# GpSimd's one-input products become two-input products, and VectorE's carry copy becomes an add of zeros in PSUM

## The chip, the cores and the metric

The kernel runs on one core of a Trainium2 chip. A core has five engines that work side by side and meet at semaphores: TensorE (PE, with its weight loads PEld), VectorE (DVE), ScalarE (ACT), GpSimd (POOL) and SyncE (SP), which here only issues DMA transfers. They share a memory of 128 partitions (SBUF); TensorE writes to a second one, PSUM, of eight banks, which VectorE and ScalarE read. The metric is the device time of one execution in microseconds.

## The reference, cut to what matters

A token sequence of 2048 positions passes two Mamba blocks with 16 states per channel, an attention-like Mamba block with 64 states, and a feed-forward block with expert choice and attention. The change lies in the selective scan of the three Mamba blocks:

```python
deltaA = jnp.exp(delta[..., None] * A)
dBu = delta[..., None] * Bm[:, :, None, :] * u[..., None]
# h[t] = deltaA[t] * h[t-1] + dBu[t], for each channel and state
y = jnp.einsum('bldn,bln->bld', h, Cm)
return y + u * D
```

There are 384 channels; `Bm` and `Cm` depend on the position and the state, `delta` and `u` on the position and the channel.

## The kernel before

Everything stays in SBUF. The blocks are numbered k = 0, 1, 2. Each is cut into four chunks of 512 positions (c). Two states form a pair, so a chunk has 8, 8 or 32 pairs (192 pair steps in all), and the 128 partitions hold 64 channels for each of the two states. The 384 channels are thus six units per pair (`UNITS`). One pair step is:

1. *B products.* `dtu_t` holds delta times u with positions on the partitions, in blocks of 128. For each of the four blocks b of a chunk and each of the two states m, the 384 channels of `dtu_t` are multiplied by one value per partition, a column of `b_t`, and written to `bu_t` in six rows of 64. That is eight products per pair. ScalarE makes six (L641, `ACT_PARTS = 6`), GpSimd the last two (L474, in `times_b`).
2. *Turning.* TensorE transposes `bu_t` into PSUM banks 3 to 6, four transposes per unit (L1194), so positions lie along the free dimension.
3. *Decay.* ScalarE makes exp(delta * A) for each unit (L665) in a ring of four slots.
4. *Scan.* VectorE runs one scan of 512 positions per unit (L888), from the decay in SBUF and the turned products in PSUM, with `state` as the first value in all chunks but the first. Results go to `h_slot`.
5. *Carry.* After a chunk's scan, the last value of each of the six units has to be kept for the next chunk. `carry` (L868) copies these six numbers per partition from `h_slot` to `state`. VectorE issues it right behind the first scan of the following pair; there are 144, as the last chunk of a block needs none.
6. *C products.* GpSimd multiplies two units at a time by the row of C (L495, three per pair, 1024 elements each), in place.
7. *Sum.* TensorE adds the states up in PSUM banks 0 to 2 with the matrix `fold` (L1178). After a chunk, VectorE multiplies the sum by the gate in `take_y` (L858).

The order is written out by hand. GpSimd's, per pair: C product 0, C product 1, the two B products for the pair two steps on, C product 2. TensorE's: for each j of three, the transposes of two units of this pair and then the sum of C product j of the pair before, for which it waits on `s_hc`. VectorE waits for the transposes (`s_bu`) and the decay (`s_a`), and TensorE for all eight B products of a pair (`s_prod_act`, `s_prod_pool`). Ahead of the chunks of a block GpSimd makes the first four of its B products. SyncE loads the C rows into `c_row` when L495 has released them (L403).

Ahead of the scan of a block, `dtu_t` is filled through PSUM (L634 by ScalarE, L863 by VectorE), and `b_t` through banks 6 and 7 by ScalarE (semaphore `s_bt`). Bank 7 is used again in the output projection of the block.

Of the kernel before, what the change touches and what calls it, by code (L numbers as in the profile page):

```python
# [16 lines left out]
ALU = mybir.AluOpType  # L17
# [3 lines left out]
P = 128  # L21
# [5 lines left out]
NJ = DI // P  # L27
CK = 512
# [11 lines left out]
UNITS = 2 * NJ  # L40
D64 = 64
# [26 lines left out]
def build(nc, x, emb, norm_w, w_in, conv_w, conv_b, x_proj, dt_w, dt_b, a_log, d_skip, w_out, ffn, consts, out):  # L68


    with ExitStack() as ctx:
        def sb(name, shape, dt=F32):
            return ctx.enter_context(nc.sbuf_tensor(name, shape, dt))

        def sem(name):
            return ctx.enter_context(nc.semaphore(name))


        bank = ctx.enter_context(nc.psum_tensor("bank", [P, 8, CK], F32))
# [18 lines left out]
        state = sb("state", [P, ATT_N // 2, UNITS])  # L98
# [39 lines left out]
        h_slot = region[:, 0:HW].rearrange("p (g h t) -> p g h t", g=H_GROUPS, h=2)  # L138
        bu_t = delta.rearrange("p j t -> p (j t)").rearrange("p (s b u n d) -> p s b u n d", s=2, b=CK // P, u=UNITS, n=2)
        dtu_t = scratch[:, 0:NJ * L].rearrange("p (b u d) -> p b u d", b=L // P, u=UNITS)  # L140
        d_rep = [spare[:, 0:NJ * L // 2].rearrange("p (u t) -> p u t", u=UNITS),
                 scratch[:, NJ * L:NJ * L + NJ * L // 2].rearrange("p (u t) -> p u t", u=UNITS)]
        b_t = spare[:, NJ * L // 2:NJ * L // 2 + L // P * ATT_N]
# [101 lines left out]
        s_bt = sem("s_bt")  # L245
# [4 lines left out]
        s_prod_pool = sem("s_prod_pool")  # L250
# [3 lines left out]
        s_carry = sem("s_carry")  # L254
# [59 lines left out]
        def ck(c):  # L314
            return slice(c * CK, (c + 1) * CK)
# [4 lines left out]
        def load_k(eng, g):  # L320

            eng.dma_start(k_stack[g % 2][0:KR], qk_dram[1, HG * g:HG * g + HG].rearrange("h r t -> r h t")).then_inc(f_kload[g], 16)

        def load_q(eng, g, c):

            eng.dma_start(q_stack[0:KR, q_cols(c, 0, HG * CK)].rearrange("r (h t) -> r h t", h=HG),  # L326
                          qk_dram[0, HG * g:HG * g + HG, :, ck(c)].rearrange("h r t -> r h t")).then_inc(f_qload[c] if g else f_qfirst[c], 16)
# [124 lines left out]
        @block.gpsimd  # L452
        def _(pool):
            pool.wait_ge(s_idx_ok, 2)
            for b in range(L // P):
                pool.indirect_dma_start(tok_rows[:, b, :], None, emb,
                                        bass.IndirectOffsetOnAxis(idx[:, b:b + 1], 0)).then_inc(s_rows[b * P // CK], 16)
            for k in range(NB):
                pairs = PAIRS_OF[k]

                for c in range(2):
                    pool.wait_ge(s_exp, NC * k + c + 1)
                    pool.tensor_tensor(delta[:, :, ck(c)], delta[:, :, ck(c)], soft[:, c], ALU.add).then_inc(s_relu_exp, 1)  # L463
                for c in range(NC):
                    pool.wait_ge(s_delta, NC * k + c + 1)
                    pool.tensor_tensor(dtu[:, :, ck(c)], delta[:, :, ck(c)], u[:, :, ck(c)], ALU.mult).then_inc(s_dtu, 1)

                def times_b(s, i, c):

                    if c == 2 and i + s == 0:  # L470
                        pool.wait_ge(s_dt_dve, 8 * (k + 1))
                    for e in range(ACT_PARTS, 8):
                        b, m = e // 2, e % 2
                        pool.tensor_scalar(bu_t[:, i, b, :, m, :], dtu_t[:, 4 * c + b],  # L474
                                           b_t[:, bass.ds(s * 2 + ((4 * c + b) * 2 * pairs + 2 * i + m), 1)], None,
                                           ALU.mult).then_inc(s_prod_pool, 1)

                pool.wait_ge(s_dtu, NC * (k + 1))
                pool.wait_ge(s_d_store, 32 * (k + 1))
                for c in range(2):  # L480
                    pool.wait_ge(s_rep[c], 96 * k + 64)
                pool.wait_ge(s_bt, k + 1)
                pool.wait_ge(s_dt_act, 8 * (k + 1))
                for i in range(2):
                    times_b(0, i, 0)
                for c in range(NC):
                    base = PAIR0[k] + c * pairs

                    def scan_pool(s, end):
                        for i in range(2):  # L490
                            pool.wait_ge(s_c_bc[i], s * 16 + 16 * (base + 2))
                            for j in range(NJ):
                                group = h_slot[:, NJ * i + j]
                                pool.wait_ge(s_scan, s * UNITS + (UNITS * (base + i) + 2 * j + 2))
                                pool.tensor_tensor(group[:, :, 0:CK], group[:, :, 1:CK + 1],  # L495
                                                   c_row[:, i, :].unsqueeze(1).broadcast_to([P, 2, CK]), ALU.mult).then_inc(s_hc, 1)
                                if j == 1 and (end != "last" or c + 1 < NC):
                                    pool.wait_ge(s_bu, s * UNITS + UNITS * (base + i + 1))
                                    if end == "last":
                                        times_b(0, i, c + 1)  # L500
                                    else:
                                        times_b(s + 2, i, c)
                    for s in range(0, pairs, 2):
                        scan_pool(s, "first" if s == 0 else "last" if s == pairs - 2 else "")


            pool.wait_ge(s_resid, NC * (NB + 1))

            pool.wait_ge(f_w_raw, 32)
            pool.memset(w2_pad, 0.0).then_inc(f_pv, PV0)  # L510
            pool.tensor_tensor(w2_raw[:, 0:2, :], w2_raw[:, 0:2, :], w2_raw[:, 2:4, :], ALU.add).then_inc(f_w2_half, 1)
            pool.wait_ge(f_pv, PV0)
            pool.wait_ge(f_w2_half, 1)
            for i in range(2):
                pool.tensor_copy(w2_pad[:, i, :, :, 0:HD],
                                 w2_raw[:, i, HID:F2].rearrange("p (g j d) -> p g j d", g=NG, j=HG)).then_inc(f_w2_half, 1)
            pool.memset(k_stack[0][KR:KR + 3], 1.0).then_inc(f_k_pad, 1)
            pool.wait_ge(f_k_pad, 1)
            pool.wait_ge(f_w_turned, 32)
            pool.memset(v_sb, 0.0).then_inc(f_v_pad, 1)  # L520
            pool.wait_ge(f_v_pad, 1)
            pool.memset(v_sb[:, :, :, HD:HD + 1], 1.0).then_inc(f_v_pad, 1)
            pool.wait_ge(f_chosen, 1)
            pool.tensor_tensor(selgate, chosen, prob_bc, ALU.mult).then_inc(f_selgate, 1)
            pool.wait_ge(f_selgate, 1)
            pool.wait_ge(f_v_pad, 2)
            pool.memset(k_stack[1][KR:KR + 3], 1.0).then_inc(f_k_pad, 1)
            pool.wait_ge(f_k_pad, 2)

            for t in range(4):  # L530
                for c in range(NC):
                    pool.wait_ge(f_qk_mid, NC * t + c + 1)
                    pool.tensor_tensor(qk_part[t][:, 2, ck(c)], qk_left[:, ck(c)], qk_part[t][:, 1, ck(c)],
                                       ALU.subtract).then_inc(f_qk_lo, 1)

            for t in range(4):
                pool.wait_ge(f_qk_store[t], 16 * len(PAIRS))

            load_k(pool, 1)
            for g in range(NG - 1):  # L540
                for c in range(NC):
                    pool.wait_ge(f_p, 2 * KT * (NC * g + c + 1) + P0)
                    load_q(pool, g + 1, c)
                if g + 2 < NG:
                    load_k(pool, g + 2)
# [197 lines left out]
        def _(dve):  # L743
            chain = [0]

            def link(ins):

                chain[0] += 1
                ins.then_inc(s_v, 1)
                dve.wait_ge(s_v, chain[0])  # L750
# [49 lines left out]
            for k in range(NB):  # L800
                n, pairs = BLOCK_N[k], PAIRS_OF[k]
# [59 lines left out]
                for item in range(8, 16):  # L861
                    dve.wait_ge(s_dt_turn, 16 * k + item + 1)
                    dve.tensor_copy(dtu_t[:, item].rearrange("p u d -> p (u d)"), bank[:, 3 + item % 3, 0:DI]).then_inc(s_dt_dve, 1)  # L863

                def carry(s, i, done):

                    dve.wait_ge(s_scan, s * UNITS + done)
                    dve.tensor_scalar(state[:, bass.ds(s, 1), :].rearrange("p a (g h) -> p (a g) h", h=2),  # L868
                                      h_slot[:, NJ * i:NJ * i + NJ, :, CK], 1.0, None, ALU.mult).then_inc(s_carry, 1)

                for c in range(NC):
                    base = PAIR0[k] + c * pairs
# [616 lines left out]
```

## Time and profile before

| | |
|---|---|
| median of 3 runs | 3148.23 us (3146.14 to 3154.12) |
| the profiled execution | 3152.43 us |
| its span | 3150.6 us |
| mean granted TensorE clock | 0.903 of full |
| PE busy | 2580.6 us (82%) |
| DVE busy | 2372.3 us (75%) |
| ACT busy | 2006.8 us (64%) |
| POOL busy | 1843.6 us (59%) |

The span is the time between the first and the last instruction in the profile, the execution's own time includes what lies around it. Busy times are summed over the whole span, while the scans of the three blocks occupy only the stretches from about 159 to 431, 590 to 856 and 1032 to 2154 us.

### The profile page before, as it was taken

What the parts mean: (1) busy time and instruction counts of PE and PEld (TensorE: products, weight loads), DVE (VectorE), ACT (ScalarE), POOL (GpSimd) and SP (SyncE); (2) the same over time, 40 slices, a digit from 0 to 9 for tenths busy, and PEclk for the clock granted to TensorE, in tenths of its full rate; (3) what the DMA queues carried; (4) which work ended last, traced back from release to release, by engine and by line L of the source; (5) the groups of instructions that cost most, each with busy time, mean ns of one, the idle gap of its engine ahead of it and who ended that gap; (6) DMA issues with size and microseconds to landing.
All of it is one profiled execution on the core that took longest, in us unless ns stands there. A gap on an engine that the chain in (4) does not pass through costs nothing.

```text
span 3150.6 us, 42624 instructions
## 1 busy us (share of the span) xinstructions
PE 2580.6 (82%) x11706; PEld 1119.3 (36%) x11706; DVE 2372.3 (75%) x2615; ACT 2006.8 (64%) x3111; POOL 1843.6 (59%) x1033
## 2 busy tenths in 40 slices
PE   5878788887888877877777787778559998999998
PEld 2344332443333433433343343433423222222233
DVE  4599956899765988989898998885728887878621
ACT  2788845878636877788788787782222565656640
POOL 1399951799903999999999999994130000000000
PEclk9799988999998899999999999998676999999999
DMA  3312100221103000201110011002032001000000
GB/s 49 76 37 61 31 14 18 75 50 48 27 0 74 27 30 30 50 29 28 30 50 30 30 30 30 28 29 48 0 93 88 11 6 31 5 11 1 1 0 20
DMA packets 64882, 104.53 MB, mean 33 GB/s; under 512 B 15852, under 2 KB 23023, under 8 KB 64688
## 3 DMA queue, kind: packets, MB, share of 16 engines
q1 hardware_dynamic: 62320, 95.47, 11.2%
q0 software_dynamic: 2464, 7.87, 1.3%
q8 instruction: 48, 0.79, 0.1%
q14 instruction: 50, 0.41, 0.0%
HBM read 77.20 MB, written 16.52 MB: 30 GB/s over the span
## 4 chain that ended last, share of the span: by engine, by line
POOL 39%; PE 35%; DVE 9%; issue 9%; ACT 4%; DMA 2%; SPq 1%; DVEq 0%; ACTq 0%; POOLq 0%
POOL region L495 31%; POOL region L474 7%; PE bank L1307 6%; PE bank L1320 5%; PE bank L1336 5%; DVE region L888 3%; PE bank L1211 2%; PE bank L1178 2%; PE bank L1090 2%; PE bank L1426 2%; PE bank L1194 2%; PE bank L1377 1%; PE bank L1123 1%; DVE region L817 1%; DMA spare<-c_row 1%
## 5 line engine op out<-in xcount | busy, mean ns | idle before, releaser
L495 POOL TENSOR_TENSOR region<-region,c_row 128x1024 f32<-128x1024 f32 x576 | 1245.6, 2203 | 10.7 <-DVE region L888 10.3
L888 DVE TENSOR_TENSOR_SCAN region<-weights,state,bank 128x512 f32<-128x512 f32 x864 | 1037.9, 1270 | 154.7 <-PE bank L1194 135.1
L1178 PE MATMUL bank<-region,fold 128*64 128x512 f32 x2304 | 679.7, 672 | 328.6 <-POOL region L495 311.3
L1194 PEld LDWEIGHTS bank<-ident,region 128*128 128x128 f32 x4608 | 541.4, 151 | 542.6 <-DVE region L888 270.9
L1194 PE MATMUL bank<-ident,region 128*128 128x128 f32 x4608 | 689.1, 296 | 24.5 <-DVE region L888 11.3
L641 ACT ACTIVATE region<-scratch,spare 128x384 f32<-128x384 f32 x1152 | 690.9, 601 | 18.0 <-PE bank L1194 16.9
L969 DVE TENSOR_REDUCE max_part<-bank 128x1 f32<-128x512 f32 x768 | 478.3, 683 | 128.7 <-PE bank L1307 128.2
L665 ACT ACTIVATE weights<-scratch,a 128x512 f32<-128x512 f32 x576 | 413.3, 717 | 170.9 <-DVE region L888 169.2
L725 ACT ACTIVATE scratch<-bank 128x1024 f32<-128x1024 f32 x384 | 372.8, 1021 | 231.5 <-PE bank L1336 231.4
L665 ACT ACTIVATE weights<-spare,a 128x512 f32<-128x512 f32 x576 | 412.1, 715 | 150.2 <-DVE region L888 148.3
L474 POOL TENSOR_SCALAR region<-scratch,spare 128x384 f32<-128x384 f32 x384 | 476.9, 1263 | 5.3 <-ACT scratch L634 5.3
L888 DVE TENSOR_TENSOR_SCAN region<-weights,bank 128x512 f32<-128x512 f32 x288 | 330.0, 1218 | 46.7 <-PE bank L1194 44.5
L1178 PEld LDWEIGHTS bank<-region,fold 128*64 128x64 f32 x2304 | 120.9, 142 | 469.3 <-POOL region L495 415.2
L326 POOL DMA_DIRECT2D spare<-qk_parts x8 | 5.5, 684 | 416.9 <-ACT scratch L725 416.9
L1307 PE MATMUL bank<-region,spare 96*128 96x512 bf16 x512 | 192.5, 425 | 38.6 <-DMA spare<-qk_parts 33.9
L1320 PE MATMUL bank<-scratch,region 128*32 128x512 f32 x1536 | 205.5, 612 | 0.7 <-ACT scratch L725 0.7
L463 POOL TENSOR_TENSOR region<-region,scratch 128x1536 f32<-128x1536 f32 x6 | 20.6, 3445 | 262.2 <-ACT scratch L583 262.2
L1336 PE MATMUL bank<-spare,region 99*128 (+1 forms) x512 | 156.6, 393 | 14.2 <-DMA spare<-c_row 12.2
L868 DVE TENSOR_SCALAR state<-region 128x6 f32 (+1 forms) x144 | 165.8, 1151 | 0.0
L1090 PE MATMUL bank<-region,weights 96*128 96x512 f32 x288 | 140.1, 647 | 0.1
L1307 PEld LDWEIGHTS bank<-region,spare 96*128 (+1 forms) x512 | 43.5, 102 | 188.7 <-DVE max_part L969 115.1
L1307 PE MATMUL bank<-scratch,spare 96*128 96x512 bf16 x256 | 89.8, 397 | 6.4 <-DMA spare<-qk_parts 3.6
(197 smaller groups left out, 1864.8 us busy)
## 6 DMA issues: line engine op xcount, KB each, us to landing
c_row<-c_rows SPq DMA_DIRECT2D x384, 128.0 KB, 2.9
spare<-region SPq DMA_DIRECT2D x12, 384.0 KB, 6.6
scratch<-region SPq DMA_DIRECT2D x12, 384.0 KB, 6.9
delta_rows<-region SPq DMA_DIRECT2D x6, 768.0 KB, 4.1
spare<-delta_rows SPq DMA_DIRECT2D x6, 768.0 KB, 8.3
scratch<-delta_rows SPq DMA_DIRECT2D x6, 768.0 KB, 8.5
qk_parts<-scratch SPq DMA_DIRECT2D x12, 384.0 KB
qk_parts<-region SPq DMA_DIRECT2D x12, 384.0 KB
```

The costliest lines, as they stand in the source:

```text
L474: pool.tensor_scalar(bu_t[:, i, b, :, m, :], dtu_t[:, 4 * c + b], b_t[:, bass.ds(s * 2 + ((4 * c + b) * 2 * pairs + 2 * i + m), 1)], None, ...
L495: pool.tensor_tensor(group[:, :, 0:CK], group[:, :, 1:CK + 1], c_row[:, i, :].unsqueeze(1).broadcast_to([P, 2, CK]), ALU.mult).then_inc(s_ ...
L641: act.activation(bu_t[:, i, b, :, m, :], dtu_t[:, 4 * c + b], ACT.Copy, scale=b_t[:, bass.ds(s * 2 + ((4 * c + b) * n + 2 * i + m), 1)]).t ...
L665: act.activation(a_slot[:, (UNITS * i + u_) % A_SLOTS, :], d_rep[c % 2][:, u_, :], ACT.Exp, scale=a_sb[k][:, u_, bass.ds(s + i, 1)]).then_ ...
L725: act.activation(p_slot[:, 2 * (kt % 2) + half], bank[:, 2 * half:2 * half + 2, :], ACT.Exp).then_inc(f_p, 1)
L888: dve.tensor_tensor_scan(h_slot[:, NJ * i + j, half, 1:CK + 1], a_slot[:, (UNITS * i + u_) % A_SLOTS, :], bn(BU_BANK + (UNITS * i + u_) % ...
L969: dve.tensor_reduce(max_part[:, m // 4, m % 4:m % 4 + 1], bank[:, 5 + m % MAX_RING, :], AX_X, ALU.max).then_inc(f_mred, 1)
L1178: ins = pe.matmul(bank[D64 * half:D64 * half + D64, j, :], fold[:], h_slot[:, NJ * i + j, half, 0:CK], start=first, stop=last, tile_positi ...
L1194: ins = pe.transpose(bank[:, BU_BANK + (UNITS * i + u_) % BU_BANKS, b * P:(b + 1) * P], bu_t[:, i, b, u_].rearrange("p n d -> p (n d)"), i ...
L1307: pe.matmul(bank[:, 5 + m % MAX_RING, :], q_stack[0:KR, q_cols(c, head, P, qt * P)], k_stack[g % 2][0:KR, head, r * CK:(r + 1) * CK], star ...
L1320: ins = pe.matmul(bank[32 * h:32 * h + 32, 4, :], v_sb[:, kt, HG * g + h, :], p_slot[:, 2 * (kt % 2) + h // 2, h % 2, :], start=kt == 0, s ...
L1336: ins = pe.matmul(bank[:, h, :], k_stack[g % 2][0:KR + 3, h, kt * P:(kt + 1) * P], q_stack[0:KR + 3, q_cols(c, h, CK)], start=True, stop=True)
```

## The change

GpSimd's two B products per pair (`tensor_scalar` with a pointer to one value per partition) become `tensor_tensor` multiplies. Their second operand is the same column of `b_t`, repeated over all 384 elements with a stride of zero. Output, first operand, order and semaphores stay.

The carry, a `tensor_scalar` multiply by 1.0 with source and destination in SBUF, becomes a `tensor_tensor` add whose second operand is six zeros per partition in PSUM bank 7. VectorE writes these zeros once per block, ahead of the scan, after a wait on `s_bt`.

```diff
@@ times_b of GpSimd
                         b, m = e // 2, e % 2
-                        pool.tensor_scalar(bu_t[:, i, b, :, m, :], dtu_t[:, 4 * c + b],
-                                           b_t[:, bass.ds(s * 2 + ((4 * c + b) * 2 * pairs + 2 * i + m), 1)], None,
-                                           ALU.mult).then_inc(s_prod_pool, 1)
+                        col = (4 * c + b) * 2 * pairs + 2 * (s + i) + m
+                        pool.tensor_tensor(bu_t[:, i, b, :, m, :], dtu_t[:, 4 * c + b],
+                                           b_t[:, col:col + 1].unsqueeze(2).broadcast_to([P, UNITS, D64]), ALU.mult).then_inc(s_prod_pool, 1)
@@ VectorE, ahead of the scan of a block
+                dve.wait_ge(s_bt, k + 1)
+                link(dve.memset(bank[:, 7, 0:UNITS], 0.0))
+
                 def carry(s, i, done):
 
                     dve.wait_ge(s_scan, s * UNITS + done)
-                    dve.tensor_scalar(state[:, bass.ds(s, 1), :].rearrange("p a (g h) -> p (a g) h", h=2),
-                                      h_slot[:, NJ * i:NJ * i + NJ, :, CK], 1.0, None, ALU.mult).then_inc(s_carry, 1)
+                    dve.tensor_tensor(state[:, bass.ds(s, 1), :].rearrange("p a (g h) -> p (a g) h", h=2),
+                                      h_slot[:, NJ * i:NJ * i + NJ, :, CK], bank[:, 7, 0:UNITS].rearrange("p (g h) -> p g h", h=2),
+                                      ALU.add).then_inc(s_carry, 1)
```

## Rows read from the trace of the kernel before

**Rows 1.** The page: busy times of the span; the chain that ended last, by line

```profile
PE 2580.6 (82%) x11706; PEld 1119.3 (36%) x11706; DVE 2372.3 (75%) x2615; ACT 2006.8 (64%) x3111; POOL 1843.6 (59%) x1033
...
POOL region L495 31%; POOL region L474 7%; PE bank L1307 6%; PE bank L1320 5%; PE bank L1336 5%; DVE region L888 3%; PE bank L1211 2%; PE bank L1178 2%; PE bank L1090 2%; PE bank L1426 2%; PE bank L1194 2%; PE bank L1377 1%; PE bank L1123 1%; DVE region L817 1%; DMA spare<-c_row 1%
```

**Rows 2.** Windows over the three scan stages

```profile
core 0: us, PE busy (x) PEld busy (x) DVE busy (x) ACT busy (x) POOL busy (x), PEclk, DMA share, GB/s
158.69:431.00 272.31, 218.81 (x1132) 109.41 (x1132) 243.70 (x213) 218.43 (x372) 272.31 (x153) 0.92 0.15 41
...
1032.00:2154.00 1122.00, 883.86 (x4585) 442.34 (x4585) 984.34 (x858) 888.25 (x1511) 1121.42 (x631) 0.92 0.11 32
sum 1660.31, PE 1318.20 PEld 659.05 DVE 1464.27 ACT 1317.13 POOL 1658.65; mean PE 439.40 PEld 219.68 DVE 488.09 ACT 439.04 POOL 552.88
```

**Rows 3.** GpSimd's waits: us in total, times, longest

```profile
POOL region L495 <- DVE region L888: 10.3, 9, 2.8
```

**Rows 4.** Timeline of GpSimd, 1500 to 1530: start, us from first to last end

```profile
1508.18 2.48 POOL L474 TENSOR_SCALAR region<-scratch,spare 128x384 f32<-128x384 f32 x2
1510.61 6.49 POOL L495 TENSOR_TENSOR region<-region,c_row 128x1024 f32<-128x1024 f32 x3
1517.05 2.50 POOL L474 TENSOR_SCALAR region<-scratch,spare 128x384 f32<-128x384 f32 x2
```

**Rows 5.** Timeline of VectorE in the same stretch

```profile
1507.84 0.96 DVE L868 TENSOR_SCALAR state<-region 128x6 f32 x1
...
1508.72 7.34 DVE L888 TENSOR_TENSOR_SCAN region<-weights,state,bank 128x512 f32<-128x512 f32 x6
...
1515.97 1.71 DVE L868 TENSOR_SCALAR state<-region 128x6 f32 x1
...
1517.60 5.95 DVE L888 TENSOR_TENSOR_SCAN region<-weights,state,bank 128x512 f32<-128x512 f32 x5
```

**Rows 6.** Windows of 54 us in block 2: third chunk, fourth chunk

```profile
1588.00:1642.00 54.00, 41.83 (x212) 20.53 (x210) 49.99 (x45) 42.41 (x73) 54.00 (x32) 0.91 0.23 59
...
2020.00:2074.00 54.00, 42.96 (x223) 21.77 (x220) 42.95 (x36) 41.69 (x72) 54.00 (x31) 0.91 0.08 29
```

**Rows 7.** GpSimd's groups by line and shape: busy us, mean ns, idle before

```profile
L495 POOL TENSOR_TENSOR region<-region,c_row 128x1024 f32<-128x1024 f32 x576 | 1245.6, 2203 | 10.7 <-DVE region L888 10.3
L474 POOL TENSOR_SCALAR region<-scratch,spare 128x384 f32<-128x384 f32 x384 | 476.9, 1263 | 5.3 <-ACT scratch L634 5.3
...
L533 POOL TENSOR_TENSOR scratch<-scratch 96x512 bf16<-96x512 f32 x8 | 9.2, 1154 | 6.4 <-ACT scratch L703 6.4
...
L520 POOL MEMSET region<- 128x6144 f32 x1 | 5.2, 5223 | 62.4 <-ACT w_out_sb L692 62.4
...
L522 POOL MEMSET region<- 128x192 f32 x1 | 1.4, 1386 | 0.1
...
L515 POOL COPY region<-region 96x192 f32<-96x192 f32 x2 | 0.6, 336 | 0.1
```

**Rows 8.** Single lines of VectorE: durations least/median/most in ns

```profile
L868 DVE TENSOR_SCALAR state<-region x144: 144/1168/5910, 164.5 to 1871.5; 128x6 f32 x108, 128x6 f32<-128x6 f32 x36
...
L942 DVE TENSOR_SCALAR search_i<-bank x6: 159/159/159, 2253.2 to 2272.2; 128x1 int32<-128x1 f32 x6
```

**Rows 9.** Timeline of TensorE in the stretch of rows 4

```profile
1504.00 1.35 PE L1178 MATMUL bank<-region,fold 128*64 128x512 f32 x4 [2.17 <-POOL region L495]
...
1510.65 1.09 PE L1194 MATMUL bank<-ident,region 128*128 128x128 f32 x8
...
1512.87 1.08 PE L1178 MATMUL bank<-region,fold 128*64 128x512 f32 x4 [1.12 <-POOL region L495]
```

**Rows 10.** Windows of 2 us, TensorE alone: busy, granted clock

```profile
1504.00:1506.00 2.00, 2.00 (x8) 0.67 0.13 45
1506.00:1508.00 2.00, 2.00 (x8) 0.50 0.27 86
```

**Rows 11.** VectorE's waits in the scan stage of block 2

```profile
DVE region L888 <- PE bank L1194: 127.3, 105, 3.1
```

**Rows 12.** VectorE's groups: the gate multiply of take_y

```profile
L858 DVE TENSOR_TENSOR region<-bank,region 128x1536 f32<-128x1536 f32 x12 | 20.8, 1737 | 44.3 <-PE bank L1178 44.3
```

## Prediction

> **What bounds the kernel now.** I read the page first. TensorE has the largest busy share of the whole span, yet the chain that ended last spends 39% of the span on GpSimd, nearly all in its two scan-stage lines, L495 and L474 [rows 1]. The average misleads, so I took the windows next. In the three scan stages (8, 8 and 32 state pairs over four time chunks, 192 pair steps in all) GpSimd is busy 1658.65 of 1660.31 us, while TensorE, VectorE and ScalarE are busy 1318, 1464 and 1317 us [rows 2]. The reader is to see that GpSimd has no idle time to lose. The list of GpSimd's waits says the same: it waited for a scan 9 times, 10.3 us in total [rows 3].
>
> The timeline of GpSimd gives the beat. Two L474 products take 2.43 us from the first one's start to the next L495, three L495 products take 6.44 us, and the beat repeats every 8.87 us [rows 4]. An instruction starts some 50 ns before its forerunner's recorded end, so a product of 1.26 us holds GpSimd for 1.215 us. 192 x 8.87 = 1703 us, 54% of the span; the rest (projections, convolutions, the second half with routing, attention and MLP) is not touched.
>
> Do the others have room under this beat? VectorE starts six scans in 1.21 us each, 7.27 us per pair, and a carry follows the first scan [rows 5]. ScalarE is busy 42.4 of 54 us, 7.0 us per pair; TensorE 41.8 of 54, 6.9 us per pair [rows 6].
>
> **The change, part by part.**
>
> *GpSimd's products (L474), 384 of them.* Removed: a one-input multiply of 128x384 with a per-partition scalar, mean 1263 ns [rows 7]. Added: a two-input multiply of the same elements whose second operand is one column read 384 times with zero stride. No GpSimd row of the trace has a zero-stride innermost dimension. The nearest are two-input operations of other lengths: 512 elements take 1154 ns and 1024 take 2203 ns [rows 7]. The slope is 2.05 ns per element, so 384 give 1154 - 128 x 2.05 = 892 ns; proportionally to L495 they give 826 ns. Both operands are still read once per element, so I take the line, 892 ns, and 892 - 45 = 0.85 us of GpSimd's time. Saved: 1.215 - 0.85 = 0.365 us per product, 0.73 us per pair; the new beat is 8.87 - 0.73 = 8.14 us.
>
> Bounds. From below: if the repeated element costs no read, the product streams like GpSimd's copy, 192 elements in rows of 16 in 336 ns [rows 7]; at twice the length at most 672 ns, 0.63 us of GpSimd, beat 7.70. From above: the rows of 64 or the repeated element may cost something of their own. A memset of 192 elements that are 32 apart took 1386 ns, 7.2 ns per element, where the dense one took 5223 ns for 6144, 0.85 ns per element [rows 7]. With 7.2 ns per element the product would be 2.77 us and the beat 11.9. I choose near the two-input rows, because the copy shows that short rows are cheap and because L495 itself re-reads its c_row operand (an outer zero stride) at 2.15 ns per element.
>
> The Trainium skill speaks against this part: GPSIMD Engine Reference, section 4.1, calls one-input work on GpSimd roughly line-rate and two-input work about twice as slow as VectorE's, from the shared read port (section 2.1, about 2.5 cycles per element at 1.2 GHz). By those figures the old product would be an estimated 0.32 us and the new one 0.80 us, each before a fixed part, and the change would lose some 0.48 x 384 = 184 us. The trace agrees with the second figure and not with the first: the one-input product takes 1263 ns.
>
> Not all 384 count. The four ahead of each layer's first chunk (12) run before the scans start, where GpSimd waited 2.8 us for the first scan anyway. 372 x 0.365 = 136 us.
>
> *The carry (L868), 144 of them.* Removed: a one-input copy of 6 elements, median 1168 ns, least 144 ns, most 5910 ns [rows 8]. Six elements can't need 1.2 us; the work is the 144 ns, the rest is a wait for something. In the timeline of VectorE one carry starts while GpSimd is inside L495, and the next scan starts only 0.88 us and 1.63 us after the two carries' starts [rows 4, 5]. Added: an add of the same six elements and six zeros in PSUM. VectorE's small operations on a PSUM column take 159 ns [rows 8]; I take 0.16 us. VectorE gets back about 1.0 us per pair: from 7.27 + 1.15 = 8.4 us down to 7.43 us.
>
> On today's path this is worth nothing, and a row shows it: in the last chunk of a layer no carry is made, VectorE falls from 49.99 to 42.95 busy us per 54, and GpSimd's beat stays as it is (54.00 of 54 in both) [rows 6]. What hides it is GpSimd. Without this part, though, VectorE's 8.4 us would exceed the new beat of 8.14 us, so the carry part is what lets the first part pay in full: without it some 0.3 us x 144 = 40 us would be lost.
>
> The Trainium skill (SBUF — State Buffer, Who interferes with whom) says that a copy or tensor_scalar from SBUF to SBUF can enter a mode that takes the port pair shared with GpSimd, and that the second to issue is blocked wholly until the first finishes; an instruction with one SBUF input outside these modes isn't. The trace agrees [rows 8]: 144 ns alone against a 1168 ns median. By that rule the carry might also have held up GpSimd, at most 144 x 0.15 = 22 us, and the sum would come out at 2996 us; the timeline shows no gap of that kind [rows 4], so I leave it at nothing.
>
> *The zeros.* One memset of six PSUM elements and a semaphore round trip per layer, three in all, about 0.3 us each: 1 us. Its wait on s_bt is over by then, since the transposes that VectorE's last copies of dtu_t wait for come after it. Bank 7 isn't used in the scan (scans rotate through 3 to 6, sums are in 0 to 2). No DMA is moved and no queue's order changes.
>
> *What is late next.* GpSimd still sets the beat at 8.14 against VectorE 7.43, ScalarE 7.0, TensorE 6.9. The cross-dependence: TensorE waits for the third L495 of a pair, sums 1.0 us, transposes 1.0 us, then two scans take 2.5 us, 4.5 us in all [rows 5, 9], and GpSimd wants them one beat later. About every second pair TensorE's granted clock falls to 0.50 (its lower level, 1.2 GHz) for some 2 to 4 us after an idle wait of 2.2 us for L495 [rows 9, 10]; that adds about 2 us, 6.5 of 8.14. Shorter idle waits may make these falls rarer. At the chunk boundaries VectorE has 1.74 us of take_y more [rows 12]; GpSimd's 10.3 us of waits may grow by half, 5 us.
>
> Sum: 136 - 1 - 5 = 130 us. The profiled execution took 3152.4 us (span 3150.6 and 1.8 around it), so 3022; the median of the runs is 4.2 us lower, so 3018 us, a gain of 4.1%.
>
> **The rivals.**
>
> *Slower: the product keeps its slow part and adds a second read.* If what makes today's product slow (1263 ns against 892 for two inputs) lies in the pattern, rows of 64 or the output's gaps, it stays, and a second read of 384 elements at 0.85 ns comes on top: 1263 + 326 = 1589 ns. It decides wherever the product exceeds 1263 ns. GpSimd is full, so every us counts: 372 x 0.326 = 121 us, 3270 us. For it: no row shows the zero stride, and the strided memset is 8 times as dear per element as the dense one. Against it: the copy with rows of 16. 13%.
>
> *No change: the product costs what it did* (within 30 ns), and the carry is hidden as now: 3148 us. 5%.
>
> *Another engine takes over early.* VectorE waited 127.3 us for transposes in the third layer's 128 pairs [rows 11], 0.99 us per pair. If these waits stay beside 7.43 us of work, the beat is 8.42: gain 0.45 x 192 = 86 us, 3062 us. For it: the waits come with TensorE's lower clock, which has nothing to do with GpSimd's speed. Against it: most of them end because TensorE itself waited for L495. 14%.
>
> *Products cheaper than two inputs.* 0.63 us each, beat 7.70, still above VectorE's 7.43: 372 x 0.585 = 218 us less 6, 2936 us. 8%.
>
> **How the numbers follow.** 60% for the forecast, whose own range is 2985 (proportional cost, and the clock falls rarer) to 3045 us. With the early takeover up to 3105 and most of the cheap case down to 2950, the range 2950 to 3105 holds about 80%; outside stay no change and slower (18%) and a little below. Within 0.3% (9.4 us) is about what a measurement of this kernel can't tell from no change. Faster 0.82, same 0.05, slower 0.13.
>
> **What the changed profile would show.** L474's successor as a two-input product of 0.83 to 0.93 us; GpSimd still above 98% busy in the scan stages, at a beat near 8.14 us; the carry near 0.16 us with no long cases; VectorE's busy time in the scan stages down by about 140 us; TensorE still waiting for L495, but less. I am wrong if the product's mean is above 1.2 us, if GpSimd shows idle time before L495 of more than 30 us, or if L495 itself grows.

## The result and the profile after

The changed kernel takes 2979.49 us, the median of 4 runs (2977.14 to 2981.49), against 3148.98 us before (4 runs). The ratio is 0.946 with a 95% interval of 0.9443 to 0.9476: faster by 5.4%. The prediction was 3018 us with a range of 2950 to 3105. The profiled execution has a span of 2978.2 us, 172.4 us less than before.

The page of the changed kernel, busy times of the span (L475 is the new product, L871 the new carry, L892 the scan, L1182 the sum, L1198 the transposes):

```profile
PE 2463.7 (83%) x11706; PEld 1063.0 (36%) x11706; DVE 2253.1 (76%) x2618; ACT 2001.7 (67%) x3111; POOL 1674.0 (56%) x1033
```

Windows over its three scan stages, which answer to [rows 2]:

```profile
158.85:412.36 253.51, 209.11 (x1147) 104.69 (x1148) 228.88 (x217) 217.53 (x373) 252.84 (x156) 0.98 0.17 44
553.00:808.53 255.53, 209.88 (x1157) 105.10 (x1156) 231.38 (x219) 219.82 (x377) 252.78 (x156) 0.99 0.18 44
965.00:1986.00 1021.00, 814.52 (x4606) 408.18 (x4607) 910.57 (x866) 895.06 (x1525) 1020.55 (x636) 1.00 0.13 36
sum 1530.04, PE 1233.50 PEld 617.96 DVE 1370.84 ACT 1332.41 POOL 1526.18; mean PE 411.17 PEld 205.99 DVE 456.94 ACT 444.14 POOL 508.73
```

GpSimd is busy 1526.18 of 1530.04 us, so it still sets the end of each stage. From the first L495 to the end of the last one, the three stages took 279.4, 281.1 and 1132.3 us before and take 253.5, 253.1 and 1020.8 us now: 165.4 of the 172.4 us. The other 7 us lie outside the three stages and cannot be credited to the change: what lies outside them took 1457.8 us before and 1450.8 us after, and between 1445.6 us (the dense operand) and 1462.4 us (the copy) in the runs below, in no order that the edits explain.

GpSimd's timeline shows the new beat, as [rows 4] showed the old one:

```profile
1505.60 1.62 POOL L475 TENSOR_TENSOR region<-scratch,spare 128x384 f32<-128x384 f32 x2
1507.17 6.47 POOL L495 TENSOR_TENSOR region<-region,c_row 128x1024 f32<-128x1024 f32 x3
1513.60 1.61 POOL L475 TENSOR_TENSOR region<-scratch,spare 128x384 f32<-128x384 f32 x2
1515.17 6.47 POOL L495 TENSOR_TENSOR region<-region,c_row 128x1024 f32<-128x1024 f32 x3
```

From one pair to the next it is 8.00 us (8.87 before). Two products hold GpSimd for 1.57 us in place of 2.43; the three L495 take 6.43 us, where it was 6.44. VectorE in the same stretch, where the carry is now the short line between the scans:

```profile
1503.33 1.28 DVE L892 TENSOR_TENSOR_SCAN region<-weights,state,bank 128x512 f32<-128x512 f32 x1 [0.78 <-PE bank L1198]
1504.52 0.14 DVE L871 TENSOR_TENSOR state<-region,bank 128x6 f32 x1
1504.58 5.96 DVE L892 TENSOR_TENSOR_SCAN region<-weights,state,bank 128x512 f32<-128x512 f32 x5
```

GpSimd's groups (busy us, mean ns, idle before), against [rows 7]:

```profile
L495 POOL TENSOR_TENSOR region<-region,c_row 128x1024 f32<-128x1024 f32 x576 | 1241.9, 2185 | 15.4 <-DVE region L892 15.4
L475 POOL TENSOR_TENSOR region<-scratch,spare 128x384 f32<-128x384 f32 x384 | 309.8, 828 | 4.3 <-ACT scratch L634 4.0 <-DMA delta_rows<-region 0.3
```

Of the 15.4 us of waits before L495, 14.1 us are the waits for the first scan of each block, 4.60, 4.67 and 4.87 us (2.79, 2.82 and 2.83 us before). The first C products of the third block, before and after, in GpSimd's timelines:

```profile
1024.14 4.34 POOL L495 TENSOR_TENSOR region<-region,c_row 128x1024 f32<-128x1024 f32 x2 [2.83 <-DVE region L888]
965.16 4.33 POOL L495 TENSOR_TENSOR region<-region,c_row 128x1024 f32<-128x1024 f32 x2 [4.87 <-DVE region L892]
```

The carry's durations, least/median/most in ns, against [rows 8]:

```profile
L871 DVE TENSOR_TENSOR state<-region,bank x144: 132/138/145, 164.7 to 1728.7; 128x6 f32 x108, 128x6 f32<-128x6 f32 x36
```

### The profile page after: what moved, and what is told of

The parts are those of the page before. It is cut to its first block, busy times and chain, and to the rows that moved or that the text cites. A ratio compares the mean times of both kernels' runs of the same rounds, so it can differ in the third digit from the quotient of the medians.

```text
span 2978.2 us, 42629 instructions
## 1 busy us (share of the span) xinstructions
PE 2463.7 (83%) x11706; PEld 1063.0 (36%) x11706; DVE 2253.1 (76%) x2618; ACT 2001.7 (67%) x3111; POOL 1674.0 (56%) x1033
## 4 chain that ended last, share of the span: by engine, by line
POOL 45%; PE 34%; DVE 6%; issue 6%; ACT 5%; DMA 2%; SPq 1%; ACTq 0%; DVEq 0%; POOLq 0%
POOL region L495 38%; POOL region L475 6%; PE bank L1311 6%; PE bank L1340 5%; PE bank L1324 5%; PE bank L1215 2%; PE bank L1430 2%; PE bank L1094 2%; PE bank L1381 1%; PE bank L1127 1%; DVE region L817 1%; DMA spare<-c_row 1%; PE bank L1286 1%; PE bank L1051 1%; ACT region L641 1%
## 5 line engine op out<-in xcount | busy, mean ns | idle before, releaser
L495 POOL TENSOR_TENSOR region<-region,c_row 128x1024 f32<-128x1024 f32 x576 | 1241.9, 2185 | 15.4 <-DVE region L892 15.4
L892 DVE TENSOR_TENSOR_SCAN region<-weights,state,bank 128x512 f32<-128x512 f32 x864 | 1033.1, 1261 | 105.4 <-PE bank L1198 98.6
L1182 PE MATMUL bank<-region,fold 128*64 128x512 f32 x2304 | 623.1, 620 | 279.3 <-POOL region L495 258.6
L1198 PEld LDWEIGHTS bank<-ident,region 128*128 128x128 f32 x4608 | 496.1, 141 | 479.7 <-issue 249.3
L1198 PE MATMUL bank<-ident,region 128*128 128x128 f32 x4608 | 632.4, 280 | 16.6 <-ACT region L641 10.2
L892 DVE TENSOR_TENSOR_SCAN region<-weights,bank 128x512 f32<-128x512 f32 x288 | 328.3, 1202 | 51.5 <-PE bank L1198 48.7
L475 POOL TENSOR_TENSOR region<-scratch,spare 128x384 f32<-128x384 f32 x384 | 309.8, 828 | 4.3 <-ACT scratch L634 4.0
L1182 PEld LDWEIGHTS bank<-region,fold 128*64 128x64 f32 x2304 | 114.8, 135 | 420.5 <-POOL region L495 391.5
L1340 PE MATMUL bank<-spare,region 99*128 (+1 forms) x512 | 157.9, 396 | 14.1 <-DMA spare<-c_row 12.2
L466 POOL TENSOR_TENSOR region<-region 128x1536 f32<-128x1536 f32 x12 | 46.7, 3892 | 80.2 <-DVE region L833 80.2
```

The lines of the kernel that those rows point to most:

```text
L475: pool.tensor_tensor(bu_t[:, i, b, :, m, :], dtu_t[:, 4 * c + b], b_t[:, col:col + 1].unsqueeze(2).broadcast_to([P, UNITS, D64]), ALU.mult ...
L892: dve.tensor_tensor_scan(h_slot[:, NJ * i + j, half, 1:CK + 1], a_slot[:, (UNITS * i + u_) % A_SLOTS, :], bn(BU_BANK + (UNITS * i + u_) % ...
L1182: ins = pe.matmul(bank[D64 * half:D64 * half + D64, j, :], fold[:], h_slot[:, NJ * i + j, half, 0:CK], start=first, stop=last, tile_positi ...
L1198: ins = pe.transpose(bank[:, BU_BANK + (UNITS * i + u_) % BU_BANKS, b * P:(b + 1) * P], bu_t[:, i, b, u_].rearrange("p n d -> p (n d)"), i ...
L1340: ins = pe.matmul(bank[:, h, :], k_stack[g % 2][0:KR + 3, h, kt * P:(kt + 1) * P], q_stack[0:KR + 3, q_cols(c, h, CK)], start=True, stop=True)
```

## The experiments

Each was run beside the kernel before on the same chip; ratios are to that, with their 95% intervals. The expected texts were on record before each run. The diffs are shortened (`...`) and are against the changed kernel unless said otherwise. By "the three stages" is meant the sum of the times from the first to the last L495 of each block: 1692.8 us before, 1527.4 us in the changed kernel.

**One part alone: the products.** The carry is as before, without the zeros.

```diff
-                dve.wait_ge(s_bt, k + 1)
-                link(dve.memset(bank[:, 7, 0:UNITS], 0.0))
-                    dve.tensor_tensor(state[...], h_slot[...], bank[:, 7, 0:UNITS]..., ALU.add)
+                    dve.tensor_scalar(state[...], h_slot[...], 1.0, None, ALU.mult)
```

> The two-input products are kept, the carry goes back to the one-input copy in SBUF. Theory A (the carry part is what lets the products pay in full): VectorE has 7.27 us of scans and a carry of about 1.15 us per pair, 8.4 us against GpSimd's 7.98, so some 0.3 to 0.44 us come back in 144 pairs and the kernel takes 3020 to 3045 us, with idle time of GpSimd before L495 of 40 us and more. Theory B (the carry's long time is only waiting that adapts to the spare time of VectorE): at most 2990 us.

Measured: 3044.37 us, ratio 0.9681 (0.9656 to 0.9705). That is 65 us more than the full change, and the three stages, 1592.9 us, are longer by 65.5 us. GpSimd now waits for scans, 51 times; its waits (us in total, times, longest):

```profile
POOL region L495 <- DVE region L889: 73.6, 51, 4.6
```

Two timelines of this kernel show how. VectorE:

```profile
1429.52 0.27 DVE L869 TENSOR_SCALAR state<-region 128x6 f32 x1
1429.70 7.12 DVE L889 TENSOR_TENSOR_SCAN region<-weights,state,bank 128x512 f32<-128x512 f32 x6
1436.75 3.96 DVE L869 TENSOR_SCALAR state<-region 128x6 f32 x1
1440.62 7.13 DVE L889 TENSOR_TENSOR_SCAN region<-weights,state,bank 128x512 f32<-128x512 f32 x6
```

and GpSimd:

```profile
1436.91 1.65 POOL L475 TENSOR_TENSOR region<-scratch,spare 128x384 f32<-128x384 f32 x2
1438.48 2.20 POOL L495 TENSOR_TENSOR region<-region,c_row 128x1024 f32<-128x1024 f32 x1
1442.03 4.46 POOL L495 TENSOR_TENSOR region<-region,c_row 128x1024 f32<-128x1024 f32 x2 [1.35 <-DVE region L889]
```

The reader is to see that the wait depends on the phase. One carry passes in 0.27 us. The other starts at 1436.75, while GpSimd is at the end of an L495, sits through two products and one more L495, and ends at 1440.71, when GpSimd has been without work since 1440.68. It had itself run out of work because the scans behind the carry were late. Over the whole kernel the carry takes between 142 and 5055 ns, with a median of 560 ns. With GpSimd's beat and VectorE's load this close, such collisions cost both. Theory A's time and idle time hold, the time at the upper edge of its range; that the cost is an average wait added to an average load does not follow from them.

**One part alone: the carry.** The products are as before, the carry is new.

```diff
-                        pool.tensor_tensor(bu_t[...], dtu_t[...], b_t[...].broadcast_to(...), ALU.mult)
+                        pool.tensor_scalar(bu_t[...], dtu_t[...], b_t[...], None, ALU.mult)
```

> The carry is the add of PSUM zeros, the products go back to the one-input form. Theory A (GpSimd hides the carry wholly): 3149 us, no change within 0.3%, VectorE's busy time down by 140 us. Theory B (the one-input carry takes a turn at the shared port from GpSimd, about 0.14 us each time): 144 x 0.14 = 20 us less, 3129 us, and L495's mean falls from 2203 to about 2185 ns, as it did in the changed kernel.

Measured: 3150.84 us, ratio 1.0015 (1.0001 to 1.0029), no change within 0.3%. VectorE's idle time takes up nearly all that the carry gives back: its busy time falls by 114 us, and it is idle 72 us longer before the scans that start from `state` and 36 us longer before the others. L495's mean is 2206 ns. The group of the former, before and in this run:

```profile
L888 DVE TENSOR_TENSOR_SCAN region<-weights,state,bank 128x512 f32<-128x512 f32 x864 | 1037.9, 1270 | 154.7 <-PE bank L1194 135.1 <-issue 17.2 <-ACT weights L665 0.4
L892 DVE TENSOR_TENSOR_SCAN region<-weights,state,bank 128x512 f32<-128x512 f32 x864 | 1037.2, 1262 | 226.9 <-PE bank L1198 193.7 <-issue 32.8
```

Theory B is out: the old carry took nothing from GpSimd that shows. The parts are thus not additive: products alone 3.2%, carry alone nothing, both 5.4%.

**The carry's zeros in SBUF.** This tells what frees the carry.

```diff
+        zeros = sb("zeros", [P, UNITS])
+            link(dve.memset(zeros[:], 0.0))
-                dve.wait_ge(s_bt, k + 1)
-                link(dve.memset(bank[:, 7, 0:UNITS], 0.0))
-                                      ..., bank[:, 7, 0:UNITS]..., ALU.add)
+                                      ..., zeros[:]..., ALU.add)
```

> The changed kernel, but the zeros of the carry lie in SBUF, so the carry has two SBUF inputs. Theory A (what frees the carry is that only one input comes from SBUF): the carry waits for GpSimd again, a mean of 1 us and more, and the kernel takes 3000 to 3045 us. Theory B (what frees it is leaving the one-input form alone): 138 ns as in the changed kernel and 2979 us.

Measured: 3046.17 us, ratio 0.9684 (0.9634 to 0.9734), the same as with the old carry. The carry's durations, and GpSimd's waits for scans:

```profile
L871 DVE TENSOR_TENSOR state<-region,zeros x144: 138/465/5042, 164.4 to 1792.6; 128x6 f32 x108, 128x6 f32<-128x6 f32 x36
POOL region L496 <- DVE region L892: 72.5, 51, 4.8
```

Its 144 carries have 162.5 + 39.0 = 201.5 us of duration, 1.40 us each. The two-input form alone frees nothing; what frees the carry is that the second input comes from PSUM. The Trainium skill (SBUF — State Buffer, Who interferes with whom) says that a VectorE instruction with two SBUF inputs contends with a GpSimd instruction that reads SBUF; the trace agrees, 5042 ns at most here against 145 ns with PSUM.

**Why the old product was slow: without the pointer.**

```diff
-                        pool.tensor_tensor(bu_t[...], dtu_t[...], b_t[...].broadcast_to(...), ALU.mult)
+                        pool.tensor_scalar(bu_t[...], dtu_t[...], 0.5, None, ALU.mult)
```

> The changed kernel, but GpSimd's two products per pair multiply by the constant 0.5 in the one-input form: the column of B is left out of these products. Theory A (what made the old product slow is the pointer to one value per partition): far below 828 ns, about 336 x 2 - 45 = 500 to 650 ns. Theory B (the one-input arithmetic form itself is slow on GpSimd): about 1263 ns again, and the kernel near 3130 us.

Measured: 3109.64 us, ratio 0.9886 (0.9849 to 0.9923). Its product group:

```profile
L474 POOL TENSOR_SCALAR region<-scratch 128x384 f32<-128x384 f32 x384 | 446.1, 1189 | 4.5 <-ACT scratch L633 4.1 <-DMA delta_rows<-region 0.4
```

The pointer is worth 1263 - 1189 = 74 ns. The rest stays with a constant, so theory A is out: the one-input multiply itself is slow on GpSimd. Why it is, and whether another one-input operation is, no run shows. The time is 20 us below the expected 3130 us: the three stages, 1657.3 us, are 32 us shorter than in the run with the carry alone (1688.9), and theory B had left the pointer's part out.

**The same data without arithmetic.**

```diff
+                        pool.tensor_copy(bu_t[...], dtu_t[...])
```

> The changed kernel, but GpSimd copies its two blocks instead of multiplying them: the column of B is left out. It measures what reading 384 elements and writing them in rows of 64 costs without arithmetic. Theory A (rows of 64 are cheap): 450 to 670 ns, from 336 ns for 192 elements in rows of 16. Theory B (the gaps in the output cost something of their own): 800 ns or more. GpSimd has less to do, so VectorE and TensorE set the beat: 2900 to 2940 us with theory A.

Measured: 2873.83 us, ratio 0.9136 (0.909 to 0.9182). Its group:

```profile
L474 POOL COPY region<-scratch 128x384 f32<-128x384 f32 x384 | 187.3, 531 | 4.4 <-ACT scratch L632 4.1 <-DMA delta_rows<-region 0.3
```

Reading 384 elements and writing them in rows of 64 takes 531 ns. So neither the rows nor the output's gaps made the old product slow, and the rival that kept its slow part and added a read had no ground. The time came out below the expected 2900 us: the other engines followed down to a beat of 7.33 us.

**A dense second operand.**

```diff
-                                           b_t[:, col:col + 1].unsqueeze(2).broadcast_to([P, UNITS, D64]), ALU.mult)
+                                           dtu_t[:, 4 * c + b], ALU.mult)
```

> The changed kernel, but the second operand of GpSimd's products is a dense tile (the first operand again) in place of the column of B with zero stride. Theory A (a repeated element costs a read like any other): 828 ns as in the changed kernel, within 15 ns, 2979 us. Theory B (the zero stride saves part of a read, which is why the product came out below the line's 892 ns): 870 to 900 ns, 0.05 x 384 = 20 us more.

Measured: 2972.97 us, ratio 0.9451 (0.9412 to 0.949), that of the changed kernel (0.946). The group's mean, 1013 ns, misleads: recorded spans of neighbours overlap here, L495's mean goes up with it to 2376 ns, and the sum of GpSimd's busy time is 1674.5 us, as in the changed kernel (1674.0). The timeline decides:

```profile
1067.63 1.65 POOL L474 TENSOR_TENSOR region<-scratch 128x384 f32<-128x384 f32 x2
1069.20 6.51 POOL L493 TENSOR_TENSOR region<-region,c_row 128x1024 f32<-128x1024 f32 x3
1075.62 1.66 POOL L474 TENSOR_TENSOR region<-scratch 128x384 f32<-128x384 f32 x2
```

Two products hold GpSimd for 1069.20 - 1067.63 = 1.57 us, as with zero stride. The three stages take 1527.4 us, as in the changed kernel. A repeated element costs neither more nor less here than a new one. The new one is the first operand's own element read a second time; a dense tile at another place was not run.

**Two products in one instruction.**

```diff
-                    for e in range(ACT_PARTS, 8):
-                        b, m = e // 2, e % 2
-                        col = (4 * c + b) * 2 * pairs + 2 * (s + i) + m
-                        pool.tensor_tensor(bu_t[:, i, b, :, m, :], dtu_t[:, 4 * c + b], ...)
+                    b = 3
+                    col = (4 * c + b) * 2 * pairs + 2 * (s + i)
+                    pool.tensor_tensor(bu_t[:, i, b], dtu_t[:, 4 * c + b].unsqueeze(2).broadcast_to([P, UNITS, 2, D64]),
+                                       b_t[:, col:col + 2].unsqueeze(1).unsqueeze(3).broadcast_to([P, UNITS, 2, D64]), ...)
```

TensorE's wait for GpSimd's products counts one per pair in place of two.

> The changed kernel with GpSimd's two products of a pair merged to one instruction of 768 elements. Theory A (the changed kernel's 828 ns at 384 and 2185 ns at 1024 elements give 2.12 ns per element and a fixed part of only 14 ns): nothing to win, 2975 to 2985 us, one merged product of about 1640 ns. Theory B (a fixed part of about 105 ns, as the prediction's line had it): 192 x 0.1 = 19 us less, 2960 us.

Measured: 2960.45 us, ratio 0.9416 (0.9391 to 0.944). Its group:

```profile
L474 POOL TENSOR_TENSOR region<-scratch,spare 128x768 f32<-128x768 f32 x192 | 283.2, 1476 | 4.4 <-ACT scratch L634 4.0 <-DMA delta_rows<-region 0.4
```

This is theory B's time, for a larger reason. The three stages take 1501.1 us, 26 us less than in the changed kernel; 7 us of that do not show in the time, because the rest of the kernel took that much longer. 384 elements take 828 ns and 768 take 1476 ns: 1.69 ns per element and 180 ns of fixed part, if the merged form follows the same line. Both other lines lie above it: L495 (180 + 1.69 x 1024 = 1911, measured 2185) and L533 (180 + 1.69 x 512 = 1045, measured 1154), which works on 96 partitions and writes bf16 [rows 7]. So lines drawn through them were wrong on both counts.

**Is it L495's shift by one element?**

```diff
-                                pool.tensor_tensor(group[:, :, 0:CK], group[:, :, 1:CK + 1],
+                                pool.tensor_tensor(group[:, :, 0:CK], group[:, :, 0:CK],
```

> The changed kernel, but L495 reads the same elements that it writes, without the shift by one position, so C multiplies the states of one position earlier. Theory A (L495's 2185 ns for 1024 elements, where the merged product took 1476 for 768, comes from the shift by one element against its output): L495 falls to 180 + 1.69 x 1024 = 1910 ns and the kernel to about 2860 us. Theory B (the shift costs nothing): 2185 ns and 2979 us.

Measured: 2979.09 us, ratio 0.9474 (0.9445 to 0.9502), L495's mean 2182 ns. Theory B holds: the shift costs nothing. What makes L495 dearer per element stays open.

**Seven products on ScalarE, one on GpSimd.** ScalarE makes the seventh behind the sixth.

```diff
-ACT_PARTS = 6
+ACT_PARTS = 7
-                                if u_ < ACT_PARTS:
-                                    if end != "last" or i == 0:
-                                        times_b(s + 2 * i, 1 - i, c, u_)
+                                for e in (range(u_, ACT_PARTS) if u_ == UNITS - 1 else (u_,)):
+                                    if end != "last" or i == 0:
+                                        times_b(s + 2 * i, 1 - i, c, e)
```

On the changed kernel:

> The changed kernel with seven of the eight products per pair on ScalarE and one on GpSimd. Theory A (GpSimd alone sets the beat, and the next bound is the busiest other engine): GpSimd 7.98 - 0.79 = 7.2 us, VectorE 7.4, ScalarE 7.0 + 0.6 = 7.6, so a beat of 7.6 us and 0.38 x 192 = 73 us less, 2907 us. Theory B (waits between TensorE, VectorE and ScalarE come in before that): a beat of 7.9 or more, 2965 us or slower.

Measured: 2876.32 us (2873.96 to 2878.03), ratio 0.9149 (0.9126 to 0.9172), the fastest kernel with all of the computation. Windows of 54 us in its third block:

```profile
1054.00:1108.00 54.00, 46.88 (x274) 23.87 (x271) 51.36 (x54) 54.00 (x98) 54.00 (x31) 1.00 0.11 34
1400.00:1454.00 54.00, 48.39 (x275) 24.43 (x272) 53.04 (x52) 52.10 (x94) 51.30 (x29) 0.97 0.26 64
```

GpSimd, ScalarE and VectorE are all near full at a beat of 7.22 us. It came out 31 us below theory A, because ScalarE's estimate was too high. Its busy time of 7.0 us per pair held products and exponentials that were fed late; fed without a gap, they overlap in the record (ScalarE's timeline of this run, eight lines left out at the dots):

```profile
1446.79 1.11 ACT L641 ACTIVATE region<-scratch,spare 128x384 f32<-128x384 f32 x2
1447.80 0.71 ACT L665 ACTIVATE weights<-spare,a 128x512 f32<-128x512 f32 x1
1448.42 0.60 ACT L641 ACTIVATE region<-scratch,spare 128x384 f32<-128x384 f32 x1
1448.92 0.71 ACT L665 ACTIVATE weights<-spare,a 128x512 f32<-128x512 f32 x1
...
1454.01 1.11 ACT L641 ACTIVATE region<-scratch,spare 128x384 f32<-128x384 f32 x2
```

From start to start an exponential takes 0.62 us and a product 0.50 us: six and seven of them are 7.22 us, the beat.

The same edit on the kernel before:

> The kernel before with seven of the eight products per pair on ScalarE and one, in the old one-input form, on GpSimd; the carry in its old form. Theory A (the old carry costs VectorE what GpSimd no longer hides): GpSimd needs 8.87 - 1.215 = 7.66 us per pair, VectorE 7.1 and the carry's wait, and as in the products-only run the beat stays near 8.3 us in the 144 pairs with a carry and falls to about 7.66 in the other 48: 144 x 0.55 + 48 x 1.2 = 137 us less, 3010 us. Theory B (the carry's wait shrinks with the load of GpSimd): a beat of 7.66 throughout, 192 x 1.2 = 232 us less, 2915 us.

Measured: 2931.48 us, ratio 0.9317 (0.9295 to 0.9339). Nearer to theory B. The beat is 7.67 us where nothing collides (GpSimd's timeline):

```profile
1468.67 1.24 POOL L474 TENSOR_SCALAR region<-scratch,spare 128x384 f32<-128x384 f32 x1
1469.88 6.47 POOL L495 TENSOR_TENSOR region<-region,c_row 128x1024 f32<-128x1024 f32 x3
1476.34 1.23 POOL L474 TENSOR_SCALAR region<-scratch,spare 128x384 f32<-128x384 f32 x1
```

and the old carry found gaps: its mean was 0.94 us (95.7 + 39.3 us over 144), and GpSimd waited 22 times, 30.3 us, where it waited 51 times in the products-only run. So the old carry's price isn't a fixed duration added to VectorE's load, as theory A had it. That it depends on what GpSimd does when the carry comes is the reading that fits these two runs; none isolates it.

## Why the prediction was right

*The bound.* GpSimd set the beat before and sets it now, 8.00 against a forecast 8.14 us. Its waits before L495 grew from 10.3 to 15.4 us, which is the 5 us that the prediction took off, but by luck: all of the growth lies in the waits for the first scan of each block, ahead of the stages, where the twelve early products ended sooner. The prediction had already counted those products as nothing, rightly, so the 5 us were not lost; inside the stages the waits did not grow.

*The product's cost* is the term that was mis-sized. The step drew a line through two GpSimd rows of other lines and took 892 ns; measured were 828 ns, which the proportional estimate (826) had nearly hit by chance. One of the two rows was itself of another kind (96 partitions, bf16 written). The merged run shows why the line failed: the fixed part is 180 ns, not 105, and an element costs 1.69 ns, not 2.05. Held time fell by 1.215 - 0.785 = 0.43 us per product, not 0.365: 372 x 0.43 = 160 us in place of 136. That is 24 of the 38 us by which the forecast missed. The 5 us of waits that were not lost, and the 7 us outside the stages, which no edit explains, are another 12; the few that are left stay open.

*The rule that spoke against the change.* The Trainium skill (GPSIMD Engine Reference, section 4.1, Engine selection) calls one-input work on GpSimd roughly line-rate. For the multiply the measurement says otherwise: 1263 ns with the pointer and 1189 ns with a constant; of the one-input forms only the copy was quick (531 ns). The two-input figure of the Trainium skill (GPSIMD Engine Reference, section 2.1, Instruction dispatch, about 2.5 cycles per element) makes an estimated 0.80 us for 384 elements and 1.60 us for 768, each before a fixed part. The first is near the measured 828 ns; the second lies above the measured 1476 ns, which has its fixed part in it, so the measurement decides against this figure as a floor.

*The carry.* Predicted 0.16 us, measured 138 ns. That it is worth nothing alone was right (ratio 1.0015). That it is worth something beside the products was right too, but its size was put at 40 us where the run shows 65: the step added an average wait to an average load, while half of the real waits are short (median 560 ns), some are long (up to 5 us), and the long ones stop GpSimd as well. Without the carry part GpSimd's waits for scans are 73.6 us, not 15.4: 58 of the 65. The 22 us that the port rule might have given came to nothing (ratio 1.0015 with the carry alone).

*What was late next.* Nothing was: VectorE's waits for transposes in the third block are 105.2 us against 127.3 [rows 11] and fit beside a beat of 8.00 us. The early takeover at 8.42 us per pair was priced by adding these waits to VectorE's work. They were slack, not need: the run with seven products on ScalarE goes down to 7.22 us with the same dependences.

*The zero stride.* The dense operand shows that it neither costs nor saves anything, so the rival of the cheaper product is out; the rival of the slower one is out by the 828 ns and by the copy.

*VectorE's busy time.* Forecast 140 us less in the scan stages; the carries' own durations fell by 146 us (165.7 to 19.8), but the engine's total only by 119 us (2372.3 to 2253.1), as a waiting carry had overlapped its neighbours in the record.

## What to carry to other kernels

Where one engine is full through a whole stage, price an edit by the time that an instruction holds that engine, start to start, and take fixed and per-element parts from two sizes of the same form, not from another line. A short VectorE copy in SBUF beside a full GpSimd can wait for several of its instructions; an add of zeros from PSUM in its place was free of that, but it pays only once VectorE is near the beat. Before making the full engine's work cheaper, count whether a piece of it fits elsewhere: one product moved to ScalarE gave the old kernel more (6.8%) than the whole change (5.4%), and both together 8.5%.

## What the runs showed of the hardware

GpSimd's one-input multiply of 384 elements takes 1189 ns with a constant and 1263 ns with a pointer, its two-input multiply 828 ns, its copy 531 ns. TensorE's granted clock rose with the shorter idle waits: 1.00 in the third scan stage, with waits of 1.6 us for L495, where it was 0.92 with waits of 2.2 us [rows 2, 9]. In the stretch of [rows 10], windows of 2 us of the changed kernel show no fall (its wait for L495, then busy time and granted clock):

```profile
1501.42 1.08 PE L1182 MATMUL bank<-region,fold 128*64 128x512 f32 x4 [1.61 <-POOL region L495]
1502.00:1504.00 2.00, 1.96 (x14) 1.00 0.28 98
1504.00:1506.00 2.00, 1.97 (x14) 1.00 0.11 33
```

It moved no time here, as TensorE does not set the beat; no run tells the clock's part from the beat's.
